# Turning the MoE input rows by DMA crossbar transfers instead of fp32 transposes on TensorE

## The chip, the cores and the metric

The kernel runs on one core of a Trainium2 chip. The metric is the device time of one execution in microseconds. The core has TensorE (PE), the vector engine (DVE), the scalar engine (ACT), GpSimd (POOL) and SyncE (SP), which issues most DMA transfers here.

## The reference, cut to what matters

Sixty-four sequences of 128 tokens go through an embedding, two transformer layers (width 256), a gated slot attention block and a mixture of experts (8 routed experts, 2 chosen for each token, and a shared expert). The change touches the input of the last block only:

```python
h = h + attn(_layernorm(h), ...)
xf = _layernorm(h).reshape(N, 256)                     # N = 8192
scores = softmax(xf @ router_w)                        # router_w is 256 x 8
topk_scores, topk_idx = top_k(scores, 2)
routed = sum over the chosen experts of score * down(silu(xf @ gate_w) * (xf @ up_w))
shared = (silu(xf @ shared_gate_w) * (xf @ shared_up_w)) @ shared_down_w
h = h + shared + routed
```

## The kernel before, in words

**Two stages.** The first stage takes the sequences two at a time (32 groups, G = 2, 256 tokens each) through everything up to the router. At its end each group's normalised rows are scattered in fp32 to a table `xs_by_expert` in memory, ordered by expert, and the same rows, turned so that features lie on partitions and split into an fp16 high and an fp16 low half, are stored as `x_pairs` for the shared expert. The second stage (`later_stages_*`, from line 803) gathers the rows by expert in 71 tiles, turns them on PE and computes the routed experts and what is left of the shared one. Ten groups of the shared expert (`early`) are done in the first stage already.

**Numbers.** Big products run as three fp16 passes: high x high, high x low and low x high (`passes`, line 541). Some smaller ones run in fp32, the router's products among them.

**The order.** Every step of a group has a row in a table: its name with the engine's letter (P for PE, A for ACT, D for DVE, G for POOL, S for SP), a cost in us, the rows that it comes after, and rows of earlier groups that must be gone (buffers). `schedule` (line 196) plays these tables through and picks, engine by engine, the row that can begin first; among those that can begin at once it takes the lowest due time, which is `PACE * g - rest[at]`: 16 times the group's number less the longest path of costs and hops still ahead of the row. Shared expert rows have due times of 10,000 and more, so they fill holes. The resulting order is fixed in the program of each engine; an engine waits at a row until its semaphores allow it. PSUM's eight banks are given out by the same planner (`OPENS`, `SHUTS`).

**The tail of a group**, in order: `w/P` (the attention's last projection, on PE, line 1353), `res./D` (residual sum into HO, line 1845), `keep_h/S` (store of HO, then the clearing of one 2 MB part of the expert rows, lines 1131 and 1138), `fstat/D`, `froot/G`, `fnorm/D` (normalised rows into XN, fp32, line 1701), `mx/P` (four fp32 transposes of 128x128 into a bank, helper at line 1212), `mx/A` (two copies of the bank: XF in fp32 at line 1538 and the high half of XP in fp16), `mx/D` (low half of XP, line 1859), `keep_x/S` (store of XP, line 1135), `router/P` (four fp32 products of 128 tokens with 8 columns, helper at line 1184; each shows as two instructions), `router/D`, `rexp/A`, `choice/D`, `rank/P` (two fp16 products of 16 columns that count tokens, lines 1374 and 1375), `rank/D`, `scat/G` (four indirect transfers of XN to `xs_by_expert`, line 1654) and `gates/D`. XN, XF and XP exist once: `fnorm/D` of the next group waits until the scatter has landed.

Of the kernel before, what the change touches and what calls it, by code (L numbers as in the profile page):

```python
# [13 lines left out]
P = 128  # L14
G = 2
# [72 lines left out]
def slot_rows():  # L88
    rows = []

    def row(at, us, after=(), gone=()):
        rows.append((at, us, list(after), [(x, 1) if isinstance(x, str) else x for x in gone]))

    row("nstat/D", 1.5, ["o3.1/G"], ["norm/D"])
    row("nroot/G", .85, ["nstat/D"], ["norm/D"])
    row("norm/D", .85, ["nroot/G"], ["gx/P"])
    row("gx/P", .45, ["norm/D"])
    row("gx/A", .62, ["gx/P"], ["q/P", "k/P", "fv0/P", "fv1/P"])
    row("gx/D", .74, ["gx/A"])
    for n in "qk":  # L100
        row(n + "/P", 1.35, ["gx/D"])
        row(n + "/A", .63, [n + "/P"], [n + "/D"])
        row(n + "/D", .72, [n + "/A"], ["score/P"])
    for n in ("fv0", "fv1"):
        row(n + "/P", 1.35, ["gx/D"])
        row(n + "/A", .85, [n + "/P"], ["g/D", n + "/D"])
        row(n + "/D", .87, [n + "/A"], ["decay/P", "gexp/A", ("o/P", NVB)])
    row("lnf/A", 3.9, ["fv0/A", "fv1/A"])
    row("g/D", .72, ["lnf/A", "fv0/D", "fv1/D"])
    row("gexp/A", .66, ["g/D"], ["st/P", "gz/P"])  # L110
    row("decay/P", 1.0, ["g/D"])
    row("decay/D", .7, ["decay/P"], ["gp/P"])
    row("dexp/A", 1.3, ["decay/D"], ["slots/D"])
    row("slots/D", .7, ["dexp/A", "gexp/A"])
    row("st/P", .45, ["slots/D"])
    row("st/A", .62, ["st/P"], ["vs/P"])
    row("score/P", 1.1, ["q/D", "k/D"])
    for n in ("A0", "A1"):
        row(n + "/D", .7, ["score/P"], ["gz/P"])
    row("gz/P", 1.85, ["A0/D", "A1/D", "slots/D"])  # L120
    row("gz/D", .72, ["gz/P", "dexp/A"], ["pp/D", "zsum/D"])
    row("zmax/D", 1.9, ["gz/D"])
    row("zexp/A", .66, ["zmax/D"])
    row("pp/D", .7, ["zexp/A"])
    row("gp/P", .45, ["pp/D"])
    row("gp/A", .62, ["gp/P"], ["vs/P"])
    row("vs/P", 1.1, ["gp/A", "st/A"])
    for n in ("B0", "B1"):
        row(n + "/D", .7, ["vs/P"], ["o/P"])
    row("zsum/D", .95, ["zexp/A"], ["o/D"])  # L130
    row("o/P", 1.85, ["B0/D", "B1/D"])
    row("o/D", .72, ["o/P", "zsum/D"], ["ot/P", "ssq/A"])
    row("otanh/A", .66, ["o/D"], ["osw/D"])
    row("osw/D", .72, ["otanh/A"])
    row("ssq/A", 1.3, ["osw/D"], ["root/D"])
    row("ot/P", .45, ["osw/D"])
    row("ot/A", .62, ["ot/P"], ["w/P"])
    row("ot/D", .74, ["ot/A"])
    row("root/D", .2, ["ssq/A"], ["root/G"])
    row("root/G", .85, ["root/D"], ["res./D"])  # L140
    row("w/P", 1.35, ["ot/D"])
    row("res./D", 1.0, ["w/P", "root/G"], ["fnorm/D", "keep_h/S"])
    row("keep_h/S", 2.5, ["res./D"])
    row("fstat/D", 1.5, ["res./D"], ["fnorm/D"])
    row("froot/G", .85, ["fstat/D"], ["fnorm/D"])
    row("fnorm/D", .85, ["froot/G"], ["mx/P", "scat/G"])
    row("mx/P", .45, ["fnorm/D"])
    row("mx/A", 1.25, ["mx/P"], ["router/P", "keep_x/S"])
    row("mx/D", .74, ["mx/A"])
    row("keep_x/S", 2.5, ["mx/D"])  # L150
    row("router/P", .95, ["mx/A"])
    row("router/D", 1.15, ["router/P"], ["rexp/A", "gates/D"])
    row("rexp/A", .25, ["router/D"])
    row("choice/D", .6, ["router/D"], ["rank/P"])
    row("rank/P", .3, ["choice/D"])
    row("rank/D", 1.35, ["rank/P"], ["scat/G"])
    row("scat/G", 6.0, ["rank/D", "fnorm/D"])
    row("gates/D", .6, ["rexp/A"])
    return rows
# [26 lines left out]
OPENS |= {f"{n}/P": [n] for n in ("gx", "q", "k", "fv0", "fv1", "st", "gz", "gp", "o", "ot", "w", "mx")}  # L186
# [4 lines left out]
SHUTS |= {"decay/D": "D", "st/A": "st", "gp/A": "gp", "res./D": "w", "mx/A": "mx", "router/D": "rl", "rank/D": "rk"}  # L191
# [79 lines left out]
def build(nc, x, emb, pos, wq, wk, wv, wo, wup, bup, wdown, bdown, ga, ba, gm, bm,  # L271
# [21 lines left out]
    with ExitStack() as ctx:  # L293
# [16 lines left out]
        rw = sb("rw", [P, KB, NE])  # L310

# [116 lines left out]
        PPT, XF = (feat(cut()) for _ in range(2))  # L428
# [33 lines left out]
        s_shi = sem("setup_hi_made")  # L462
        s_slo = sem("setup_lo_made")
        s_rawt = sem("raw_transposed")
        stage_full = [sem(f"expert_stage_full{n}") for n in range(NSTAGE)]
        stage_high = sem("expert_high_made")
        stage_low = sem("expert_low_made")
# [26 lines left out]
        xm_ready = sem("moe_x_ready")  # L494
# [3 lines left out]
        xn_ready = sem("moe_x_normed")  # L498
# [71 lines left out]
        def wait_staged(eng):  # L570
            eng.wait_ge(stage_low, 3 * NX)
            for n in range(NEW):
                eng.wait_ge(wt_stored[n], 16 * len(range(n, NX, NEW)))
# [11 lines left out]

        steps = [0]
# [13 lines left out]
        with nc.Block() as block:  # L600
# [73 lines left out]
            def _(dve):  # L674
# [18 lines left out]
                link(dve.tensor_scalar(nws[:, 1], nwc[:, 1], WS, None, ALU.mult))  # L693
                dve.wait_ge(s_sfull, 1)
                link(dve.tensor_copy(idx[:, 0:SEQS], bank[0][:, 0:SEQS]))

# [429 lines left out]
        with nc.Block() as block:  # L1126
            @block.sync
            def _(sp):
# [3 lines left out]

                def keep_x(g):
                    sp.wait_ge(xm_ready, g + 1)
                    sp.dma_start(xpd[g], XP.rearrange("p a k t -> p (a k t)")).then_inc(xp_stored, 16)
# [5 lines left out]
                def keep_weights(e):  # L1141
                    sp.wait_ge(stage_low, 3 * e + 3)
                    sp.dma_start(wtab[e * P:(e + 1) * P, :],
                                 EW[e % NEW].rearrange("p w a k d -> p (w a k d)")).then_inc(wt_stored[e % NEW], 16)

                for n in range(NSTAGE, 3 * NX):
                    sp.wait_ge(stage_low, n - NSTAGE + 1)
                    load_expert(sp, n)
                    if n % 3 == 2:
                        keep_weights(n // 3 - 1)  # L1150
                keep_weights(NX - 1)
                clear(0)
                for at, g in ORDER:
                    if at == "keep_h/S":
                        keep_h(g)
                        if g + 1 < NG:
                            sp.wait_ge(xs_zeroed, 16 * (g + 1))
                            clear(g + 1)
                    elif at == "keep_x/S":
# [6 lines left out]
                    elif at == "eload/S":  # L1166
                        sp.wait_ge(xp_stored, 16 * (g + 1))
                        sp.wait_ge(ho_stored, 16 * (g + 1))
                        if g >= NHB:
                            sp.wait_ge(*filled(g - NHB, "eu1"))  # L1170
                            sp.wait_ge(es_stored, 16 * (g - NHB + 1))
                        sp.dma_start(XPB[g % NHB].rearrange("p a k t -> p (a k t)"), xpd[g]).then_inc(ex_ready[g % NHB], 16)
                        sp.dma_start(flat(HB[g % NHB]), hd[g]).then_inc(ex_ready[g % NHB], 16)
                    elif at == "estore/S":
                        sp.wait_ge(*taken(g, "ey"))
                        sp.dma_start(ad[g], flat(HB[g % NHB])).then_inc(es_stored, 16)
                later_stages_sp(sp)

            @block.tensor
            def _(pe):  # L1180
# [178 lines left out]
                def moe(g, n, stem):  # L1359
                    if stem == "mx":  # L1360
                        pe.wait_ge(xn_ready, g + 1)
                        turn(g, XN, n)
                    elif stem == "router":
                        pe.wait_ge(*taken(g, "mx"))
                        vacant(g, "rl")
                        for j in range(G):
                            i = products(ps(g, "rl")[:, j * NE:(j + 1) * NE],
                                         [(XF[:, k, j * P:(j + 1) * P], rw[:, k]) for k in range(KB)])
# [34 lines left out]
                def do(g, n, stem, l, q):  # L1403
# [4 lines left out]
                    elif stem in ("mx", "router", "rank"):  # L1408
                        moe(g, n, stem)
                    else:  # L1410
                        slot(g, n, stem, q)
# [5 lines left out]
            def _(act):  # L1417
# [115 lines left out]
                def moe(g, n, stem):  # L1533
                    if stem == "mx":
                        after(xp_stored, 16 * g)
                        past(g - 1, "rl")
                        act.wait_ge(*filled(g, n))
                        act.activation(flat(XF), ps(g, n)[:], ACT.Copy)
                        take(g, n, flat(XP[:, 0]))
# [18 lines left out]
                def do(g, n, stem, l, q):  # L1558
                    if stem in ("et", "eh"):
                        early(g, n, stem, q)  # L1560
                    elif stem == "stage":
# [3 lines left out]
                        act.activation(expert_half(g, 0), STAGE[g % NSTAGE], ACT.Copy, scale=WS).then_inc(stage_high, 1)  # L1565
                    elif l is not None:
                        layer(g, n, stem, l, q)
                    elif stem in ("mx", "rexp"):
# [8 lines left out]
            def _(pool):  # L1577
# [62 lines left out]
                def do(g, n, stem, l, q):  # L1640
# [6 lines left out]
                    elif stem == "scat":  # L1647
                        pool.wait_ge(xs_zeroed, 16 * g + 16)
                        pool.wait_ge(slot_ready, g + 1)
                        pool.wait_ge(xn_ready, g + 1)  # L1650
# [10 lines left out]
            def _(dve):  # L1661
# [94 lines left out]
                def slot(g, n, stem, q):  # L1756
# [94 lines left out]
                    elif stem == "fnorm":  # L1851
                        past(g - 1, "mx")
# [3 lines left out]
                def moe(g, n, stem):  # L1856
                    if stem == "mx":
                        dve.wait_ge(*taken(g, n))
                        dve.tensor_tensor(flat(XP[:, 1]), flat(XF), flat(XP[:, 0]), ALU.subtract).then_inc(xm_ready, 1)
                    elif stem == "router":  # L1860
                        dve.wait_ge(*filled(g, "rl"))
                        release(g, "rl", dve.tensor_copy(lg[:], ps(g, "rl")[:, 0:G * NE].rearrange("p (j e) -> p j e", j=G)))
# [58 lines left out]
                def do(g, n, stem, l, q):  # L1921
# [4 lines left out]
                    elif stem == "stage":  # L1926
                        dve.wait_ge(stage_high, g + 1)
                        dve.scalar_tensor_tensor(expert_half(g, 1), STAGE[g % NSTAGE], WS, expert_half(g, 0),
                                                 ALU.mult, ALU.subtract).then_inc(stage_low, 1)
                    elif l is not None:  # L1930
                        layer(g, n, stem, l, q)
                    elif stem in ("mx", "router", "choice", "rank", "gates"):
# [34 lines left out]
```

## Time and profile before

| | us |
|---|---|
| median of 3 runs | 2286.23 |
| lowest and highest | 2285.64, 2286.94 |
| the profiled execution | 2284.49 |
| its span, first to last instruction | 2282.4 |
| busy: PE, DVE, ACT, POOL | 2152.0, 1765.2, 1371.3, 1506.6 |

The profile is of one execution. The first stage runs to about 1770 us, the second from there to the end. In timelines, consecutive instructions of one line are merged to one row with their count; PE's ends are modelled and reach into the next row, so the distance of two starts says how long a group holds PE. A releaser behind an arrow is what ended an engine's idle time.

### The profile page before, as it was taken

The page shows a single profiled execution, that of the slowest core. Times are in us where ns is not written, and L with a number is a line of the kernel's source. Part 1 is how long each engine was busy: PE and PEld are TensorE (multiplying, and loading weights), DVE is VectorE, ACT ScalarE, POOL GpSimd, SP SyncE. Part 2 cuts the span into 40 slices and gives each one's busy share as a digit, 9 for nine tenths or more (in the row PEclk, how much of TensorE's full clock was granted, in tenths as well). Part 3 has the DMA queues.
Part 4 walks back from the last instruction along what each step waited for, and adds up shares of the span by engine and source line. Part 5 has one row for each costly group of instructions (what it writes and reads, how often), then busy time and mean ns, then how long its engine had stood idle before and what let it go on. Part 6 is the DMA issues. An engine that isn't in the chain of part 4 may idle for free. (4 is left out here: it accounts for less than half of the span.)

```text
span 2282.4 us, 52030 instructions
## 1 busy us (share of the span) xinstructions
PE 2152.0 (94%) x18981; PEld 1894.2 (83%) x18981; DVE 1765.2 (77%) x4217; ACT 1371.3 (60%) x3091; POOL 1506.6 (66%) x1349
## 2 busy tenths in 40 slices
PE   3389999999999999999999999999997999999998
PEld 2278888888888888888888888888786888888887
DVE  3456788888888888888888888889887566665777
ACT  3456676666766666766667766666642455554555
POOL 0277867777767777677777677766412566664776
PEclk9599999999999999999999999999998999999999
DMA  6800011122211123111222111123343655744775
GB/s 178 308 11 10 11 48 66 61 71 87 82 66 61 62 74 103 64 64 61 68 82 89 66 61 61 66 98 126 112 160 132 202 173 172 252 129 112 220 219 185
DMA packets 135867, 243.71 MB, mean 107 GB/s; under 512 B 22848, under 2 KB 63744, under 8 KB 135616
## 3 DMA queue, kind: packets, MB, share of 16 engines
q1 hardware_dynamic: 98736, 157.87, 19.7%
q0 software_dynamic: 32400, 81.06, 12.0%
q8 instruction: 155, 2.54, 0.5%
q10 hardware_dynamic: 4480, 1.46, 0.4%
q14 instruction: 96, 0.79, 0.1%
HBM read 137.55 MB, written 138.15 MB: 121 GB/s over the span
## 5 line engine op out<-in xcount | busy, mean ns | idle before, releaser
L1472 ACT ACTIVATE arena<-bank,bupc 128x256 f32<-128x256 f32 (+1 forms) x1024 | 391.5, 489 | 167.1 <-PE bank L1184 165.2
L1274 PE MATMUL bank<-Wdn,arena 128*128 128x256 f16 x3072 | 369.8, 274 | 1.0 <-DVE arena L1744 1.0
L1184 PE MATMUL bank<-arena,Wup 128*128 128x256 f16 x3072 | 363.0, 273 | 3.8 <-DVE arena L1706 3.8
L1184 PEld LDWEIGHTS bank<-arena,Wup 128*128 128x128 f16 x3072 | 300.0, 98 | 39.2 <-DVE arena L1706 3.1
L1274 PEld LDWEIGHTS bank<-Wdn,arena 128*128 128x128 f16 x3072 | 297.1, 99 | 38.7 <-DVE arena L1744 1.3
L891 PE MATMUL bank<-arena 128*128 128x256 f16 x2760 | 320.3, 273 | 7.6 <-DMA arena<-x_pairs 6.5
L1593 POOL TENSOR_SCALAR arena<-arena,mv_o,rstd_o 128x256 f32<-128x256 f32 x128 | 182.8, 1432 | 210.1 <-issue 200.7
L891 PEld LDWEIGHTS bank<-arena 128*128 128x128 f16 x2760 | 269.0, 98 | 40.8 <-DMA arena<-x_pairs 9.1
L1428 ACT ACTIVATE arena<-bank 128x512 f32<-128x512 f32 (+2 forms) x352 | 196.7, 562 | 101.6 <-PE bank L1184 58.5
L1744 DVE TENSOR_TENSOR arena<-arena 128x512 f16<-128x512 f32 x256 | 185.5, 733 | 49.9 <-ACT arena L1472 48.3
L1654 POOL DMA_INDIRECT xs_by_expert<-arena,cur x128 | 127.5, 996 | 95.0 <-issue 66.7
L1212 PE MATMUL bank<-ident,arena 128*128 128x128 f32 x1152 | 161.9, 276 | 25.7 <-DVE arena L1712 18.3
L856 POOL DMA_INDIRECT arena<-xs_by_expert,ridx x142 | 134.9, 950 | 73.5 <-issue 42.7
L1600 POOL TENSOR_TENSOR arena<-arena,gb 128x512 f32<-128x512 f32 x128 | 178.1, 1392 | 7.8
L1593 POOL TENSOR_SCALAR arena<-arena,mv_m,rstd_m 128x256 f32<-128x256 f32 x128 | 175.1, 1378 | 5.6 <-POOL rstd_m L1586 5.5
L1604 POOL TENSOR_TENSOR arena<-arena,gb 128x512 f32<-128x512 f32 x128 | 174.6, 1364 | 5.3
L941 PE MATMUL bank<-arena 128*128 128x256 f16 x1380 | 169.6, 273 | 5.9 <-DVE arena L1028 5.9
L882 POOL DMA_INDIRECT arena<-y_by_slot,yidx x128 | 134.1, 1048 | 61.4 <-issue 38.7
L975 ACT ACTIVATE arena<-arena 128x512 f16<-128x512 f32 x115 | 72.5, 630 | 168.8 <-DVE arena L1023 168.4
L1212 PEld LDWEIGHTS bank<-ident,arena 128*128 128x128 f32 x1152 | 134.3, 142 | 36.5 <-DVE arena L1712 19.4
L941 PEld LDWEIGHTS bank<-arena 128*128 128x128 f16 x1380 | 134.5, 98 | 22.6 <-DVE arena L1028 6.7
L1028 DVE TENSOR_TENSOR arena<-arena 128x512 f16<-128x512 f32 x115 | 79.6, 692 | 85.2 <-ACT arena L975 85.2
(217 smaller groups left out, 4685.6 us busy)
## 6 DMA issues: line engine op xcount, KB each, us to landing
xs_by_expert<-zero SPq DMA_DIRECT2D x32, 2048.0 KB, 7.9
y_by_slot<-arena SPq DMA_DIRECT2D x71, 256.0 KB, 2.3
h_rows<-arena SPq DMA_DIRECT2D x32, 256.0 KB, 2.1
x_pairs<-arena SPq DMA_DIRECT2D x32, 256.0 KB, 2.0
arena<-x_pairs SPq DMA_DIRECT2D x32, 256.0 KB, 4.7
arena<-h_rows SPq DMA_DIRECT2D x32, 256.0 KB, 5.0
out<-arena SPq DMA_DIRECT2D x32, 256.0 KB, 2.8
expert_weights<-arena SPq DMA_DIRECT2D x10, 768.0 KB, 5.1
```

Source lines behind the costliest of these rows:

```text
L856: pool.indirect_dma_start(XR[i % NXR][:, j], None, xs, bass.IndirectOffsetOnAxis(ridx[:, i, j:j + 1], 0)).then_inc(xr_ready[i % NXR], 16)
L891: i = pe.matmul(dst, lhs, rhs, start=(n == 0), stop=(n == len(pairs) - 1))
L941: i = pe.matmul(bank[6 + use % 2][:, j * D:(j + 1) * D], h[:, c, k, j * P:(j + 1) * P], w[:, 2, a, k], start=opens and q == 0, stop=shuts ...
L1184: i = pe.matmul(dst, lhs, rhs, start=(n == 0), stop=(n == len(pairs) - 1))
L1212: i = pe.transpose(ps(g, name)[:, k * GT + j * P:k * GT + (j + 1) * P], src[:, j, k * P:(k + 1) * P], ident[:])
L1274: i = pe.matmul(ps(g, n)[:, j * D:(j + 1) * D], xa[:, k, j * P:(j + 1) * P], wa[:, k], start=q + j + k + p == 0, stop=q == 3 and j == G - ...
L1428: act.activation(dst, ps(g, name)[:] if src is None else src, ACT.Copy, **kw).then_inc(free[BANK[name, g]], 1)
L1472: i = act.activation(dst[:, m], ps(g, n)[:, m * GT:(m + 1) * GT], ACT.Relu, scale=IWS, bias=bupc[:, l, 2 * q + m:2 * q + m + 1])
L1593: i = pool.tensor_scalar(dst[:, j], src[:, j], mv[:, j, 0:1], rstd[:, j:j + 1], ALU.subtract, ALU.mult)
L1600: pool.tensor_tensor(dst, dst, gb[:, l, n:n + 1].to_broadcast([P, G, D]), ALU.mult).then_inc(pool_step, 1)
L1604: pool.tensor_tensor(dst, dst, gb[:, l, n:n + 1].to_broadcast([P, G, D]), ALU.add).then_inc(sem, 1)
L1744: dve.tensor_tensor(flat(AP[l][(4 * g + q) % NAP][:, 1]), flat(RT[l][q % 2]), flat(AP[l][(4 * g + q) % NAP][:, 0]), ALU.subtract).then_inc ...
```

## The change: what it does

The rows are split before they are turned. DVE still writes the normalised rows in fp32 to XN. Then ACT casts them to fp16 as the high half (`mh/A`) and DVE subtracts to get the low half (`ml/D`), both by token in a new buffer XNP that takes XF's place. SP issues two crossbar transfers for each group (`mt/S`, `turn_x`), one for each sequence, of 128 partitions x 512 fp16 elements each, from XNP into XP. The router reads XP's halves and the router's weights, split and scaled by 64 in the setup (`rwp`), as 12 fp16 products for each group in place of four fp32 ones; DVE scales the logits back as it copies them. The bank `mx` and its row on PE are gone. The scatter stays fp32, and the second stage still turns its rows on PE. Two staging semaphores are merged with those of the setup, and a shared expert's load waits for all stores of that kind issued so far. The core of the diff:

```diff
-    row("fnorm/D", .85, ["froot/G"], ["mx/P", "scat/G"])
-    row("mx/P", .45, ["fnorm/D"])
-    row("mx/A", 1.25, ["mx/P"], ["router/P", "keep_x/S"])
-    row("mx/D", .74, ["mx/A"])
-    row("keep_x/S", 2.5, ["mx/D"])
-    row("router/P", .95, ["mx/A"])
+    row("fnorm/D", .85, ["froot/G"], ["ml/D", "scat/G"])
+    row("mh/A", .62, ["fnorm/D"], ["mt/S"])
+    row("ml/D", 1.1, ["mh/A"])
+    row("mt/S", 3.0, ["ml/D"], ["router/P", "keep_x/S"])
+    row("keep_x/S", 2.5, ["mt/S"])
+    row("router/P", .7, ["mt/S"])
...
-        PPT, XF = (feat(cut()) for _ in range(2))
+        PPT = feat(cut())
+        XNP = cut().bitcast(F16).rearrange("p (j a d) -> p j a d", j=G, a=2)
...
+                dve.tensor_scalar(rwp[:, 0], rw[:], WS, None, ALU.mult)
                 dve.wait_ge(s_sfull, 1)
                 link(dve.tensor_copy(idx[:, 0:SEQS], bank[0][:, 0:SEQS]))
+                dve.scalar_tensor_tensor(rwp[:, 1], rw[:], WS, rwp[:, 0], ALU.mult, ALU.subtract)
...
+                def turn_x(g):
+                    if g:
+                        sp.wait_ge(*filled(g - 1, "rl"))
+                        sp.wait_ge(xp_stored, 16 * g)
+                    sp.wait_ge(xn_ready, 2 * g + 2)
+                    for j in range(G):
+                        sp.dma_start(XP[:, :, :, j * P:(j + 1) * P].rearrange("p a k t -> p (a k) t"),
+                                     XNP[:, j].rearrange("p a d -> p (a d)"), transpose=True).then_inc(xm_ready, 16)
+
                 def keep_x(g):
-                    sp.wait_ge(xm_ready, g + 1)
+                    sp.wait_ge(xm_ready, 16 * G * (g + 1))
...
-                            sp.wait_ge(es_stored, 16 * (g - NHB + 1))
+                            sp.wait_ge(es_stored, 16 * kept[0])
...
-                    if stem == "mx":
-                        pe.wait_ge(xn_ready, g + 1)
-                        turn(g, XN, n)
-                    elif stem == "router":
-                        pe.wait_ge(*taken(g, "mx"))
+                    if stem == "router":
+                        pe.wait_ge(xm_ready, 16 * G * (g + 1))
                         vacant(g, "rl")
                         for j in range(G):
-                            i = products(ps(g, "rl")[:, j * NE:(j + 1) * NE],
-                                         [(XF[:, k, j * P:(j + 1) * P], rw[:, k]) for k in range(KB)])
+                            i = by_token(ps(g, "rl")[:, j * NE:(j + 1) * NE], both(rwp), both(XP), j)
...
-                    if stem == "mx":
-                        after(xp_stored, 16 * g)
-                        past(g - 1, "rl")
-                        act.wait_ge(*filled(g, n))
-                        act.activation(flat(XF), ps(g, n)[:], ACT.Copy)
-                        take(g, n, flat(XP[:, 0]))
+                    if stem == "mh":
+                        after(xm_ready, 16 * G * g)
+                        act.wait_ge(xn_ready, 2 * g + 1)
+                        act.activation(XNP[:, :, 0], XN, ACT.Copy).then_inc(mh_made, 1)
...
-                        pool.wait_ge(xn_ready, g + 1)
+                        pool.wait_ge(xn_ready, 2 * g + 1)
...
-                        past(g - 1, "mx")
+                        after(xn_ready, 2 * g)
                         after(xs_stored, 16 * G * 2 * g)
                         apply(g, "f", HO, XN, xn_ready)
...
-                    if stem == "mx":
-                        dve.wait_ge(*taken(g, n))
-                        dve.tensor_tensor(flat(XP[:, 1]), flat(XF), flat(XP[:, 0]), ALU.subtract).then_inc(xm_ready, 1)
+                    if stem == "ml":
+                        dve.wait_ge(mh_made, g + 1)
+                        dve.tensor_tensor(XNP[:, :, 1], XN, XNP[:, :, 0], ALU.subtract).then_inc(xn_ready, 1)
                     elif stem == "router":
                         dve.wait_ge(*filled(g, "rl"))
-                        release(g, "rl", dve.tensor_copy(lg[:], ps(g, "rl")[:, 0:G * NE].rearrange("p (j e) -> p j e", j=G)))
+                        release(g, "rl", dve.tensor_scalar(lg[:], ps(g, "rl")[:, 0:G * NE].rearrange("p (j e) -> p j e", j=G),
+                                                           IWS, None, ALU.mult))
...
-                        dve.wait_ge(stage_high, g + 1)
+                        dve.wait_ge(s_shi, NSET + g + 1)
```

## Rows read from the trace of the kernel before

**Rows 1.** The page: busy us by engine, and PE's granted clock in 40 slices.

```profile
PE 2152.0 (94%) x18981; PEld 1894.2 (83%) x18981; DVE 1765.2 (77%) x4217; ACT 1371.3 (60%) x3091; POOL 1506.6 (66%) x1349
...
PEclk9599999999999999999999999999998999999999
```

**Rows 2.** Stretches: us, busy PE, PEld, DVE, ACT, POOL; PEclk, DMA share, GB/s.

```profile
600.00:800.00 200.00, 200.00 (x1786) 177.49 (x1785) 174.34 (x463) 133.85 (x321) 151.36 (x130) 1.00 0.21 71
...
1700.00:1800.00 100.00, 83.58 (x705) 71.23 (x703) 69.05 (x160) 30.38 (x57) 36.62 (x37) 0.93 0.47 154
```

**Rows 3.** Waits of PE from 200 to 1500 us: total, times, longest.

```profile
PE bank L1212 <- POOL arena L1604: 2.1, 2, 1.4
PE bank L1184 <- DVE arena L1706: 1.7, 1, 1.7
```

**Rows 4.** Timeline of PE, slot 13 and the next `w`: start, length, work.

```profile
947.57 1.47 PE L1184 MATMUL bank<-Wao,arena 128*128 128x256 f16 x12
...
965.63 0.60 PE L1212 MATMUL bank<-ident,arena 128*128 128x128 f32 x4
966.07 2.78 PE L1184 MATMUL bank<-arena,Wup 128*128 128x256 f16 x24
...
976.31 0.95 PE L1184 MATMUL bank<-rw,arena 128*128 128x8 f32 x8
977.12 2.78 PE L1184 MATMUL bank<-arena,Wup 128*128 128x256 f16 x24
...
995.81 1.47 PE L1184 MATMUL bank<-Wao,arena 128*128 128x256 f16 x12
```

**Rows 5.** PE around `rank` of slot 13, and the weight loads of that form.

```profile
985.73 0.17 PE L1374 MATMUL bank<-member,strict 128*128 128x16 f16 x1
985.76 0.17 PE L1375 MATMUL bank<-member,ones 128*128 128x16 f16 x1
985.78 1.47 PE L1274 MATMUL bank<-Wdn,arena 128*128 128x256 f16 x12
...
L1374 PEld LDWEIGHTS bank<-member,strict 128*128 128x128 f16 x24 | 2.3, 98 | 0.3
```

**Rows 6.** Timelines of DVE and ACT, tail of slot 13.

```profile
955.93 0.73 DVE L1701 TENSOR_SCALAR arena<-arena,mv_f,rstd_f 128x256 f32<-128x256 f32 x2
...
968.13 0.69 DVE L1859 TENSOR_TENSOR arena<-arena 128x512 f16<-128x512 f32 x1
...
967.04 0.57 ACT L1538 ACTIVATE arena<-bank 128x512 f32<-128x512 f32 x1
```

**Rows 7.** Timelines of POOL (slot 13's scatter) and DVE (slot 14's normalisation).

```profile
992.20 1.00 POOL L1654 DMA_INDIRECT xs_by_expert<-arena,cur  x1 [0.30 <-issue]
...
996.07 0.97 POOL L1654 DMA_INDIRECT xs_by_expert<-arena,cur  x1 [0.30 <-issue]
...
1004.17 0.73 DVE L1701 TENSOR_SCALAR arena<-arena,mv_f,rstd_f 128x256 f32<-128x256 f32 x2
```

**Rows 8.** SP's timeline; DMA issues: count, KB each, median us to landing.

```profile
952.53 0.43 SPq L1138 DMA_DIRECT2D xs_by_expert<-zero  x1
...
xs_by_expert<-zero SPq DMA_DIRECT2D x32, 2048.0 KB, 7.9
...
x_pairs<-arena SPq DMA_DIRECT2D x32, 256.0 KB, 2.0
...
xs_by_expert<-arena,cur POOLq DMA_INDIRECT x128, 2.4
...
bupc<-in_L_tok_bup ACTq DMA_DIRECT2D x2, 4.0 KB, 13.7
```

**Rows 9.** Timelines of DVE and PE where the first stage ends.

```profile
1715.04 0.74 DVE L1701 TENSOR_SCALAR arena<-arena,mv_f,rstd_f 128x256 f32<-128x256 f32 x2 [1.14 <-DMA xs_by_expert<-arena,cur]
...
1718.94 0.96 PE L1184 MATMUL bank<-rw,arena 128*128 128x8 f32 x8
...
1756.47 2.72 PE L1184 MATMUL bank<-arena 128*128 128x256 f16 x12 [5.17 <-issue]
```

More of the change, by code:

```diff
@@ L185 @@
 OPENS |= {f"dn0.{l}/P": [f"dn.{l}"] for l in range(2)}
-OPENS |= {f"{n}/P": [n] for n in ("gx", "q", "k", "fv0", "fv1", "st", "gz", "gp", "o", "ot", "w", "mx")}
+OPENS |= {f"{n}/P": [n] for n in ("gx", "q", "k", "fv0", "fv1", "st", "gz", "gp", "o", "ot", "w")}
 OPENS |= {f"{n}{b}/P": [f"{n}{b}"] for b in range(2) for n in ("eg", "eu")} | {"ed0/P": ["ey"]}
@@ L190 @@
 SHUTS |= {f"{n}/D": n for n in ("gx", "q", "k", "fv0", "fv1", "A0", "A1", "gz", "B0", "B1", "o", "ot")}
-SHUTS |= {"decay/D": "D", "st/A": "st", "gp/A": "gp", "res./D": "w", "mx/A": "mx", "router/D": "rl", "rank/D": "rk"}
+SHUTS |= {"decay/D": "D", "st/A": "st", "gp/A": "gp", "res./D": "w", "router/D": "rl", "rank/D": "rk"}
 SHUTS |= {"el0/D": "eg0", "em0/D": "eu0", "el1/D": "eg1", "em1/D": "eu1", "ey/D": "ey"}
@@ L310, in build @@
         rw = sb("rw", [P, KB, NE])
+        rwp = sb("rwp", [P, 2, KB, NE], F16)
         ident = sb("ident", [P, P])
@@ L461, in build @@
         s_sfull = sem("setup_bank_full")
-        s_shi = sem("setup_hi_made")
-        s_slo = sem("setup_lo_made")
+        s_shi = sem("weight_high_made")
+        s_slo = sem("weight_low_made")
         s_rawt = sem("raw_transposed")
         stage_full = [sem(f"expert_stage_full{n}") for n in range(NSTAGE)]
-        stage_high = sem("expert_high_made")
-        stage_low = sem("expert_low_made")
         full = [sem(f"bank_full{b}") for b in range(8)]
@@ L493, in build @@
         sq_ready = sem("squares_summed")
-        xm_ready = sem("moe_x_ready")
+        mh_made = sem("moe_x_high_made")
+        xm_ready = sem("moe_x_turned")
         ho_stored = sem("h_stored")
@@ L497, in build @@
         wt_stored = [sem(f"weights_stored{n}") for n in range(NEW)]
-        xn_ready = sem("moe_x_normed")
+        xn_ready = sem("moe_x_normed_and_halved")
         xs_zeroed = sem("rows_zeroed")
@@ L570, in wait_staged @@
         def wait_staged(eng):
-            eng.wait_ge(stage_low, 3 * NX)
+            eng.wait_ge(s_slo, NSET + 3 * NX)
             for n in range(NEW):
@@ L584, in att_dst @@
             return Wao[:, a, k]
+        NSET = 4 * NL + 5
         steps = [0]
@@ L1141, in keep_weights @@
                 def keep_weights(e):
-                    sp.wait_ge(stage_low, 3 * e + 3)
+                    sp.wait_ge(s_slo, NSET + 3 * e + 3)
                     sp.dma_start(wtab[e * P:(e + 1) * P, :],
@@ L1146, in _ @@
                 for n in range(NSTAGE, 3 * NX):
-                    sp.wait_ge(stage_low, n - NSTAGE + 1)
+                    sp.wait_ge(s_slo, NSET + n - NSTAGE + 1)
                     load_expert(sp, n)
@@ L1152, in _ @@
                 clear(0)
+                kept = [0]
                 for at, g in ORDER:
@@ L1158, in _ @@
                             clear(g + 1)
+                    elif at == "mt/S":
+                        turn_x(g)
                     elif at == "keep_x/S":
@@ L1176, in _ @@
                         sp.dma_start(ad[g], flat(HB[g % NHB])).then_inc(es_stored, 16)
+                        kept[0] += 1
                 later_stages_sp(sp)
@@ L1407, in do @@
                         early(g, n, stem, q)
-                    elif stem in ("mx", "router", "rank"):
+                    elif stem in ("router", "rank"):
                         moe(g, n, stem)
@@ L1564, in do @@
                             act.wait_ge(wt_stored[g // 3 % NEW], 16 * (g // 3 // NEW))
-                        act.activation(expert_half(g, 0), STAGE[g % NSTAGE], ACT.Copy, scale=WS).then_inc(stage_high, 1)
+                        act.activation(expert_half(g, 0), STAGE[g % NSTAGE], ACT.Copy, scale=WS).then_inc(s_shi, 1)
                     elif l is not None:
                         layer(g, n, stem, l, q)
-                    elif stem in ("mx", "rexp"):
+                    elif stem in ("mh", "rexp"):
                         moe(g, n, stem)
@@ L1926, in do @@
                     elif stem == "stage":
-                        dve.wait_ge(stage_high, g + 1)
+                        dve.wait_ge(s_shi, NSET + g + 1)
                         dve.scalar_tensor_tensor(expert_half(g, 1), STAGE[g % NSTAGE], WS, expert_half(g, 0),
-                                                 ALU.mult, ALU.subtract).then_inc(stage_low, 1)
+                                                 ALU.mult, ALU.subtract).then_inc(s_slo, 1)
                     elif l is not None:
                         layer(g, n, stem, l, q)
-                    elif stem in ("mx", "router", "choice", "rank", "gates"):
+                    elif stem in ("ml", "router", "choice", "rank", "gates"):
                         moe(g, n, stem)
```

## The prediction

> **What bounds the kernel now.** I read the page's busy shares first: TensorE (PE) leads with 94% of the span at nearly full granted clock [rows 1]. A mean says little here, so the next view is the table by stretches [rows 2]: from 600 to 800 us, the steady part of the first stage, PE is busy for the whole 200 us, the vector engine (DVE) for 174.34, the scalar engine (ACT) for 133.85; from 1700 to 1800, where one stage hands over to the next, PE is busy for only 83.58 of 100. The waits of PE confirm it: between 200 and 1500 us there are two rows with 3.8 us in all [rows 3]. So in the first stage PE is the bound, and its own work is the currency: an instruction taken off PE is worth its place in PE's queue, and what other engines lose costs nothing until PE has to wait. The second thing to see is how the tail of a group (two sequences; I call it a slot) is strung out. In slot 13 the projection `w` starts at 947.57, the turning of the normalised rows at 965.63, the router's products at 976.31 [rows 4], the scatter at 992.20 [rows 7]; the normalisation was done at 956.6 [rows 6]. The turning waited 9 us after its input, and the router 8.7 us after its copy. Nothing was late: the planner gives each row a due time, 16 per slot less the longest path still ahead, and the tail has the least ahead. One slot is 48.24 us (`w` at 947.57 and at 995.81 [rows 4]; the normalisations lie as far apart [rows 6, 7]).
>
> **PE's terms.** Removed in each of 32 slots: four fp32 transposes, which hold the queue from 965.63 to 966.07, 0.44 us, and the fp32 router products, eight instructions from 976.31 to 977.12, 0.81 us [rows 4]. Together 1.25 us, 40.0 us over 32 slots. Added: 12 fp16 products with 128x128 weights and 8 columns (2 halves of a slot x 2 blocks x 3 passes). No such row exists. From below, the two counting products of `rank` (fp16, 128x128 weights, 16 columns) start at 985.73 and 985.76 and the next group's at 985.78: 0.03 us each [rows 5]. From above, if each had to wait for the whole of its weight load, 98 ns [rows 5]. That is 0.36 to 1.18 us a slot, 11.5 to 37.6 us in all. I take 0.03, as rank's form is almost the same one. PE's gain: 40.0 - 11.5 = 28.5 us, and 2.4 at the dear end.
>
> **ACT, DVE, POOL.** ACT loses two copies out of a bank (the first at 967.04, 0.57 [rows 6]) and gets one cast of 512 columns, about 0.6: nothing, as it has idle time [rows 2]. DVE swaps one fp32 subtraction of 512 columns (0.69, at 968.13 [rows 6]) for the same subtraction with its result in strided halves; the scaled copy of 16 logits replaces a plain one; two tiny operations in the setup lie under the loads. I cost these at nothing, under PE's 200 of 200; without that cover they would be at most 0.1 us a slot. POOL issues the same four scatters and waits for the same normalised rows. The renamed staging semaphores only count on from the setup's numbers, in the same order: nothing. A bank less is held, which only loosens the plan.
>
> **SP and the transfers.** SP issues two transfers more a slot, 0.43 us each going by the issue of the clearing [rows 8], 0.9 us on a queue that sleeps most of a slot. They stand behind the 2 MB clearing of the expert rows (7.9 us to land [rows 8]); it is issued right after `keep_h`, at 952.53 in slot 13 [rows 8], so it has landed by about 960.4. `turn_x` waits first for the router of the slot before and its pair store, both long done, then for DVE's subtraction; behind it on SP are `keep_x`, which now waits for the landing, `keep_h` of the next slot tens of us later, and the shared expert's loads and stores. These loads now wait for every store issued so far and not for one three back, which costs about a landing, 2 us, ten times, off PE's path while other work is there. How long the two crossbar transfers take is not in this trace. The lower bound is the plain pair store of the same 256 KB, 2.0 us; the upper is the load of 4 KB in single elements, 13.7 us [rows 8], with its queueing. I take 4.0 us for the pair: two transfers, each with the 2.0 of the nearest row.
>
> **Is that hidden?** In the steady part, yes. From the planner's costs, `router/P` has 11.61 ahead of it before and 11.36 after; `w/P` has 20.59 before and, with the new steps (.62, 1.1, 3.0 and hops for .45 and 1.25), 23.38 after. Their distance in due time grows from 8.98 to 12.02. In the trace 8.98 stands for 28.7 us (947.57 to 976.31 [rows 4]), so 12.02 stands for about 38.4: the router moves some 9.7 us later, relative to `w`. The rows are normalised 9 us after `w` starts. But XN is one buffer: the scatter now begins at about 44.6 + 9.7 = 54.3 us after `w` and holds XN for its four issues (992.20 to 997.04 [rows 7]) and 2.4 us to land [rows 8], till 61.8, which is 13.6 us into the next slot, where the normalisation now starts at 8.4 (1004.17 less 995.81, the next `w` [rows 4, 7]). It slips by about 5 us. Of the 29 us from normalised rows to router about 24 are left; 1.4 go to cast and subtraction and some to DVE's queue, so I count 20 us of room for the transfers, five times my estimate. **At the end of the stage** it is not hidden. There the last normalisation (1715.04) waited 1.14 us for the scatter of slot 30, and the router follows at 1718.94 [rows 9]: 3.25 us after the rows are there. New: 0.6 + 0.7 + 0.43 + 4.0 us, 5.7, so 2.5 more. As slot 31 stands on slot 30's scatter, this is paid twice: 5 us. The shared expert's filler work after it still waits for loads (5.17 us before 1756.47 [rows 9]), and may take some of this up or add a little.
>
> **A rule against the change.** The row shows four transposes on PE in 0.44 us, 0.11 each [rows 4]. The Trainium skill, page "VectorE: DVE Perf Modes", section "The three transpose paths", gives 1309 ns for a 128x128 block by the DMA crossbar against 390 ns on TensorE, and its rules for kernel authors keep such a block on TensorE if PSUM will do. Eight blocks one after the other would be 10.5 us by that page, an estimate: still inside the 20 us, but twice 6.5 us more at the end of the stage, 2276 by it and 2263 by the rows. No run here shows the transfer yet.
>
> **Sum.** The profiled execution took 2284.49 us, its span 2282.4; the median of the runs is 2286.23, 1.74 above. 2284.5 - 28.5 + 5 = 2261.0; plus 1.7 for the median: 2262.7, so 2263.
>
> **Rivals.**
> A, the forecast: 2263. Its own range is 2252 (the handover costs nothing and the filler packs better) to 2277 (product at about 0.065 us, handover 5 to 7). 0.68.
> B, products are as dear as their weight loads: 2.4 gained, 5 lost: 2289, no difference that can be told. For it: the fp32 router products hold 0.1 us each. Against: rank's three starts. 0.07.
> C, slower: DVE blocks on XN. `fnorm` stands in DVE's queue right after the planned end of the scatter, which the plan gives 6.0 and the trace about 7.2 us [rows 7, 8]; all that DVE owes PE is queued behind it. If the wait of some 1.5 us reaches PE in each of 26 steady slots, 39 us come and 23.5 go: 2302. It decides from 0.9 us of PE wait a slot. Against it: DVE has 25 us idle in 200 [rows 2], 6 a slot, and PE's inputs lie ready for many us. 0.12.
> D, transfers need more than the 20 us of room, as they would if done element by element (then the change doesn't do what it says): at 25 us, 5 x 26 = 130 us of waits, 2393. Against it: the room is longer than any landing of [rows 8]. 0.04.
> E, transfers are slow but inside the room: at the upper bound of 13.7 us the last two slots pay 9.7 more each, 19: 2282, still faster. For it: turning two-byte elements is finer work than a plain copy of 2.0. Against: nothing but the nearest row. 0.09. The page named above stands nearer to this rival than to A.
>
> **How the numbers follow.** About 0.2% (4.6 us) is what a measurement of this kernel tells from no change. Faster by more: A and E, 0.77. Within it: B, 0.07. Slower: C and D, 0.16. A's own range with E and B holds some 8 in 10: 2252 to 2290.
>
> **What would show it.** Right: starts of the 12 router products about 0.03 us apart; PE still without waits from 200 to 1500; a slot of 47.4 us instead of 48.24; the router some 36 to 38 us after `w`; the transfers landing in 3 to 6 us. Handover: normalisation to router about 6 us in the last slot. Wrong: router rows of PE with idle time behind the crossbar transfers (D), idle of PE behind DVE with DVE idle at line 1701 behind the scatter (C), a product near 0.1 us (B), or a handover that grows by more than 10 us, where my term for the end of the stage would be what failed.

## The result

The changed kernel takes 2318.18 us (median of 4 runs, 2314.26 to 2321.72) against 2285.93 us of the kernel before (median of 4): a ratio of 1.0146, 95% interval 1.013 to 1.0162. It is slower by 32 us where 23 us less were forecast. The profiled execution, the longest of the four, took 2321.72 us with a span of 2320.0.

**Where the time went.** The first view is again the table by stretches of the kernel after; columns as in [rows 2].

```profile
600.00:800.00 200.00, 193.47 (x1742) 168.04 (x1741) 171.00 (x446) 129.94 (x315) 148.32 (x126) 1.00 0.24 75
...
1700.00:1800.00 100.00, 81.06 (x757) 70.45 (x756) 84.44 (x219) 30.10 (x60) 23.54 (x25) 0.94 0.45 149
```

PE was busy for all of the 200 us from 600 to 800 before; now 6.5 us of them are idle. The waits say who waited for whom: PE from 200 to 1500 us,

```profile
PE bank L1229 <- DVE arena L1792: 32.9, 23, 2.7
PE bank L1201 <- DVE arena L1717: 4.7, 22, 0.5
PE bank L1229 <- POOL arena L1615: 2.2, 2, 1.4
```

and DVE from 400 to 1400 us, 20 slots:

```profile
DVE arena L1712 <- DMA xs_by_expert<-arena,cur: 86.3, 20, 5.4
DVE arena L1746 <- PE bank L1270: 27.5, 41, 1.7
```

Line 1712 is the normalisation (1701 before). It waits for the scatter to land in each of 20 slots, 4.3 us a slot, where the kernel before had no such row in this stretch. The placing of the loss follows from the starts of `w` in slots 0 and 25 on PE's timeline, here of the kernel after:

```profile
322.55 1.47 PE L1201 MATMUL bank<-Wao,arena 128*128 128x256 f16 x12
...
1554.32 1.47 PE L1201 MATMUL bank<-Wao,arena 128*128 128x256 f16 x12
```

Before, they stood at 320.42 and 1522.94. So 2.1 us are lost before slot 0 and 29.3 us in the 25 slots after it: 1231.8 us against 1202.5. The second stage begins its first turning at 1806.76 (before 1772.44), 2.9 us lost on the way there, and lasts 3.3 us longer (513.2 against 510.0). Together 37.6 us, the difference of the two spans. The 2.1 us before slot 0 mean little: in the runs below, that `w` starts anywhere from 317.29 to 323.83. Nearly all of it is lost in the steady part, 1.17 us a slot.

**One slot.** PE's timeline, slot 13 and the next `w`, against [rows 4]:

```profile
962.96 1.47 PE L1201 MATMUL bank<-Wao,arena 128*128 128x256 f16 x12
...
974.74 1.04 PE L1229 MATMUL bank<-ident,arena 128*128 128x128 f32 x8
977.06 0.63 PE L1229 MATMUL bank<-ident,arena 128*128 128x128 f32 x4 [1.28 <-DVE arena L1792]
977.66 1.47 PE L1201 MATMUL bank<-arena,Wup 128*128 128x256 f16 x12
...
982.63 1.47 PE L1201 MATMUL bank<-arena,Wup 128*128 128x256 f16 x12
984.31 1.48 PE L1201 MATMUL bank<-arena,Wup 128*128 128x256 f16 x12 [0.20 <-DVE arena L1717]
...
999.24 2.78 PE L1201 MATMUL bank<-arena,Wup 128*128 128x256 f16 x24
1001.86 0.45 PE L1201 MATMUL bank<-rwp,arena 128*128 128x8 f16 x12
1002.17 1.47 PE L1291 MATMUL bank<-Wdn,arena 128*128 128x256 f16 x12
...
1012.24 1.47 PE L1201 MATMUL bank<-Wao,arena 128*128 128x256 f16 x12
```

The slot takes 49.28 us (962.96 to 1012.24) where it took 48.24. PE's own terms came out as hoped: the turning is gone (0.44), and the 12 router products hold PE from 1001.86 to 1002.17, 0.31 us for 0.81 before. That is 0.94 us less, so 47.3 us would be the slot without waits. The missing 2.0 us stand in two places: four transposes wait 1.28 us for DVE and then take 0.60 until the next start in place of 0.44, and a group of 12 products takes 1.68 us (982.63 to 984.31) in place of 1.31. That is 1.8 of the 2.0. Now DVE's timeline in the same slot:

```profile
970.40 0.62 DVE L1705 TENSOR_SCALAR vare_o<-mv_o 128x2 f32<-128x2 f32 x1
975.41 0.84 DVE L1712 TENSOR_SCALAR arena<-arena,mv_f,rstd_f 128x256 f32<-128x256 f32 x2 [4.39 <-DMA xs_by_expert<-arena,cur]
976.17 0.41 DVE L1791 TENSOR_SCALAR arena<-bank 128x256 f32<-128x256 f32 x1
976.51 0.41 DVE L1792 SCALAR_TENSOR_TENSOR arena<-arena,bank 128x256 f32<-128x256 f32 x1
```

DVE stood still for 4.39 us before the normalisation. The row behind it at 976.51 is of line 1792, the line that PE waited for in the list above, and ends at 976.92; PE's transposes go on at 977.06. POOL and SP say why the scatter landed so late. POOL:

```profile
964.13 1.07 POOL L1665 DMA_INDIRECT xs_by_expert<-arena,cur  x1 [1.26 <-issue]
...
968.04 0.96 POOL L1665 DMA_INDIRECT xs_by_expert<-arena,cur  x1 [0.31 <-issue]
```

SP, with the transfers of the change (SPq is SP's DMA queue):

```profile
966.27 0.32 SPq L1135 DMA_DIRECT2D h_rows<-arena  x1
966.63 1.18 SPq L1151 DMA_DIRECT2D xs_by_expert<-zero  x1
986.74 2.50 SPq L1143 DMA_TRANSPOSE arena<-arena  x2
990.48 0.33 SPq L1148 DMA_DIRECT2D x_pairs<-arena  x1
```

The scatter of slot 12 is issued from 964.13, 1.2 us after slot 13's `w`, and in its midst, at 966.63, SP issues the 2 MB clearing. The last scatter, issued at 968.04, lets the normalisation start at 975.41, 7.4 us later; in [rows 7, 8] the median landing was 2.4. The DMA issues of the kernel after, columns as in [rows 8]:

```profile
xs_by_expert<-zero SPq DMA_DIRECT2D x32, 2048.0 KB, 8.9
...
arena<-arena SPq DMA_TRANSPOSE x64, 2.5
```

The crossbar transfers land in 2.5 us. From the first issue (986.74) to the pair's store (990.48) it is 3.7 us, with the router 11 us further on. They never were late in the steady slots.

### The profile page after: what moved, and what is told of

It is laid out like the page before. It is cut to its first block, busy times and chain, and to the rows that moved or that the text cites. A ratio compares the mean times of both kernels' runs of the same rounds, so it can differ in the third digit from the quotient of the medians.

```text
span 2320.0 us, 52060 instructions
## 1 busy us (share of the span) xinstructions
PE 2141.6 (92%) x18981; PEld 1863.7 (80%) x18981; DVE 1782.2 (77%) x4219; ACT 1353.4 (58%) x3059; POOL 1511.6 (65%) x1349
## 4 chain that ended last, share of the span: by engine, by line
PE 37%; DVE 23%; DMA 11%; issue 11%; POOL 8%; ACT 1%; DVEq 0%; SPq 0%; POOLq 0%; ACTq 0%
PE bank L1201 14%; DMA xs_by_expert<-arena,cur 8%; PE bank L895 7%; POOL xs_by_expert L1665 4%; PE bank L945 4%; PE bank L1360 3%; DVE arena L1826 2%; POOL arena L886 2%; PE bank L1270 2%; PE bank L1291 2%; DVE arena L1755 1%; DVE arena L1816 1%; DVE arena L1717 1%; DMA arena<-xs_by_expert,ridx 1%; PE bank L904 1%
## 5 line engine op out<-in xcount | busy, mean ns | idle before, releaser
L1201 PE MATMUL bank<-arena,Wup 128*128 128x256 f16 x3072 | 371.2, 275 | 12.7 <-DVE arena L1717 12.7
L1441 ACT ACTIVATE arena<-bank 128x512 f32<-128x512 f32 (+1 forms) x320 | 177.7, 564 | 93.5 <-PE bank L1201 60.8
L1229 PE MATMUL bank<-ident,arena 128*128 128x128 f32 x1024 | 147.6, 277 | 60.8 <-DVE arena L1792 33.1
L1615 POOL TENSOR_TENSOR arena<-arena,gb 128x512 f32<-128x512 f32 x128 | 180.2, 1408 | 5.0
L1229 PEld LDWEIGHTS bank<-ident,arena 128*128 128x128 f32 x1024 | 118.8, 142 | 75.8 <-issue 40.2
L1611 POOL TENSOR_TENSOR arena<-arena,gb 128x512 f32<-128x512 f32 x128 | 164.4, 1285 | 8.1
```

What stands on the lines that cost most here:

```text
L1201: i = pe.matmul(dst, lhs, rhs, start=(n == 0), stop=(n == len(pairs) - 1))
L1229: i = pe.transpose(ps(g, name)[:, k * GT + j * P:k * GT + (j + 1) * P], src[:, j, k * P:(k + 1) * P], ident[:])
L1441: act.activation(dst, ps(g, name)[:] if src is None else src, ACT.Copy, **kw).then_inc(free[BANK[name, g]], 1)
L1615: pool.tensor_tensor(dst, dst, gb[:, l, n:n + 1].to_broadcast([P, G, D]), ALU.add).then_inc(sem, 1)
```

## The experiments

The theory after this reading, **XN**: the new due times put the router 10 us and the scatter 6 us further behind their `w`, so that the scatter runs past the next `w` and meets the clearing; the one buffer XN is held, and DVE's queue stands behind the normalisation. Rivals: the crossbar traffic disturbs others, or PE's new order is worse in itself.

**Same order, two buffers for the rows** (e2).

```diff
-    row("fnorm/D", .85, ["froot/G"], ["ml/D", "scat/G"])
+    row("fnorm/D", .85, ["froot/G"], ["ml/D", ("scat/G", 2)])
...
-        O, TO, HO, XN = (tok(cut()) for _ in range(4))
+        O, TO, HO = (tok(cut()) for _ in range(3))
+        XNS = [tok(cut()) for _ in range(2)]
...
-                        after(xs_stored, 16 * G * 2 * g)
+                        after(xs_stored, 16 * G * 2 * (g - 1))
```

> The changed kernel with its order untouched, but two buffers for the normalised rows in turn, so that the normalisation waits for the scatter two slots back. Theory XN: DVE's 4.3 us wait at the normalisation and PE's waits of 1.5 us a slot go, 25 slots x about 2 us = 50 us less than 2318: 2262 to 2272. Rival crossbar: 2312 to 2322. Rival order (PE's new order is worse in itself): 2300 to 2322.

Measured: 2258.42 us, ratio 0.9874 (0.9844 to 0.9904). PE's waits from 400 to 1400 us, 33.4 us in the changed kernel, shrink to one row,

```profile
PE bank L1202 <- DVE arena L1718: 0.4, 1, 0.4
```

and a slot is 47.3 us (`w` at 934.96 and 982.26). The planner gives the same order for every engine as in the changed kernel, the crossbar transfers are the same: both rivals fall, and some 60 us of the 2318 hang on one buffer.

**Clearing moved, one buffer** (e3). The edit takes the clearing from behind `keep_h` to behind `keep_x`:

```diff
                     if at == "keep_h/S":
                         keep_h(g)
-                        if g + 1 < NG:
-                            sp.wait_ge(xs_zeroed, 16 * (g + 1))
-                            clear(g + 1)
...
                     elif at == "keep_x/S":
                         keep_x(g)
+                        if g + 1 < NG:
+                            sp.wait_ge(xs_zeroed, 16 * (g + 1))
+                            clear(g + 1)
```

> The changed kernel with the 2 MB clearing issued behind keep_x, not behind keep_h. Theory XN with collision (the last scatters stand behind the 2 MB clearing, issued 2 to 3 us after the first of them, and land 7 us after their issue in place of 2.4): the scatter lands 2.4 to 3 us after its last issue, DVE's wait at the normalisation falls from 4.3 to under 1 us, and the time is 2262 to 2280. Theory XN without collision (the scatter is late by the order alone): the wait stays at 4 us, 2312 to 2322.

Measured: 2270.38 us, ratio 0.9931 (0.9912 to 0.995). The same stretch of its timelines, POOL's last scatter of a slot and DVE's normalisation:

```profile
943.80 0.96 POOL L1665 DMA_INDIRECT xs_by_expert<-arena,cur  x1 [0.30 <-issue]
...
946.70 0.72 DVE L1712 TENSOR_SCALAR arena<-arena,mv_f,rstd_f 128x256 f32<-128x256 f32 x2
```

2.9 us from the last scatter's issue to the normalisation in place of 7.4, and no idle time before it. DVE's wait there from 400 to 1400 us was 86.3 us in 20 slots; now it is

```profile
DVE arena L1712 <- DMA xs_by_expert<-arena,cur: 4.2, 5, 1.5
```

So the scatter was held up by the clearing, not late by its place alone. It stays 12 us above the two buffers. PE's waits without a releaser (`issue`) from 1450 us to the second stage are 14.8 us in its profile against 3.7 in that of e2, which is of that size; what makes them was not tried.

**The order shifted in the kernel before** (e4): no crossbar, no fp16 router, only an empty row in the planner's table.

```diff
     row("mx/A", 1.25, ["mx/P"], ["router/P", "keep_x/S"])
+    row("pause/S", 2.94, ["mx/A"])
...
-    row("router/P", .95, ["mx/A"])
+    row("router/P", .95, ["pause/S"])
```

> The kernel before, no crossbar transfer and no fp16 router, with an empty row of 2.94 us in the planner's table between the copy (mx/A) and the router, which puts router and scatter as much later in the order as the change did. Theory XN: DVE waits about 4 us a slot at the normalisation behind the scatter, PE waits 1.5 to 2 us a slot, and with no gain on PE the time is 2286 + 25 x 1.5 to 2.0 = 2320 to 2338. Rival crossbar: 2284 to 2290, as before.

Measured: 2345.23 us, ratio 1.0263 (1.0233 to 1.0294), some 7 us above the range of the theory; the slot is 49.9 us (`w` at 967.52 and 1017.46), 1.7 us longer than before. PE's waits from 400 to 1400 us:

```profile
PE bank L1185 <- DVE arena L1707: 29.7, 20, 1.9
```

PE waits for DVE once a slot, as in the changed kernel, with none of the change's instructions in the program. DVE's wait at the normalisation (line 1702 here) from 400 to 1400 us, POOL's last scatter of slot 12 and the normalisation of slot 13:

```profile
DVE arena L1702 <- issue: 56.0, 16, 4.2
...
973.33 0.96 POOL L1655 DMA_INDIRECT xs_by_expert<-arena,cur  x1 [0.30 <-issue]
...
980.29 1.23 DVE L1702 TENSOR_SCALAR arena<-arena,mv_f,rstd_f 128x256 f32<-128x256 f32 x2 [3.32 <-issue]
```

The profile names no releaser in 16 of these slots. The place, the 7.0 us after the last scatter's issue, the clearing issued amid the scatter (970.67), and e8 below, where the wait is gone, say that it is the same one. The range was passed by what it left out, the end of the stage: of the 54.0 us between the profiled spans, 39.9 lie between `w` of slots 0 and 25, and 13.1 between there and the second stage.

Then the same kernel with two buffers for the rows (e8, the edit of e2 on top):

> The kernel before with its order shifted by the empty row of 2.94 us (2345 us with one buffer), and with two buffers for the normalised rows. Theory XN: the shifted order costs nothing once the rows are not held: 2280 to 2292, slot of 48.2 us. Rival order (the later router hurts in itself): 2310 or more.

Measured: 2286.2 us, ratio 1.001 (0.9997 to 1.0023), slot 48.3 us. The order is that of e4, engine by engine. The later router costs nothing once the rows aren't held: the pair e4 and e8 shows a loss of the same size, 59 us, without the change.

**Plain copies in place of the crossbar** (e5).

```diff
-                        sp.dma_start(XP[:, :, :, j * P:(j + 1) * P].rearrange("p a k t -> p (a k) t"),
-                                     XNP[:, j].rearrange("p a d -> p (a d)"), transpose=True).then_inc(xm_ready, 16)
+                        sp.dma_start(XP[:, :, :, j * P:(j + 1) * P].rearrange("p a k t -> p (a k) t"),
+                                     XNP[:, j].rearrange("p a (k t) -> p (a k) t", k=KB)).then_inc(xm_ready, 16)
```

> The changed kernel with each crossbar transfer replaced by a plain copy of the same bytes between the same buffers; what it leaves out is the turning of the rows, so router and shared expert work on rows that aren't turned. Order and waits are untouched. Theory XN: the crossbar has no part in the loss, the 4 us wait at the normalisation stays, 2310 to 2322. Rival crossbar: the loss goes with the crossbar, under 2275.

Measured: 2307.44 us, ratio 1.0107 (1.0085 to 1.0129), below the range of the theory and far above the rival's. So it was run again (e10) beside the changed kernel (e9) on one chip:

> The changed kernel once more, beside the plain copies on the same chip, because the plain copies gave 2307 us where both theories had 2310 or more or under 2275. Theory XN: 2314 to 2322 again, with the 4 us wait at the normalisation.

> The plain copies once more, beside the changed kernel on the same chip; again it leaves out the turning. If the crossbar itself costs something, it is the difference of these two: theory XN puts it at 0 to 10 us (shorter issues on SP, 64 x 0.9 us, mostly beside other work, and the handover), rival crossbar at over 30.

Measured: 2316.87 us, ratio 1.0131 (1.0114 to 1.0148), for the change, and 2309.21 us, ratio 1.0104 (1.0087 to 1.0121), for the plain copies. DVE's wait at the normalisation from 400 to 1400 us, first the changed kernel (e9):

```profile
DVE arena L1712 <- DMA xs_by_expert<-arena,cur: 87.1, 20, 5.6
```

and the plain copies (e10):

```profile
DVE arena L1712 <- DMA xs_by_expert<-arena,cur: 87.1, 20, 5.3
```

The same wait stands in both. The changed kernel takes 7.7 us more than the one with plain copies; the intervals of the two ratios overlap, so this size is rough, and with the rows not turned the router also picks other experts, so the second stage works on other rows. Nothing of it lies in the steady slots: `w` of slots 0 and 25 stand 1231.1 us apart in e9 and 1231.9 in e10. From slot 25 to the second stage it is 250.1 against 245.7. It is no part of the 60 us, as e2 keeps the crossbar.

**Due times as before** (e1), by two lowered costs in the planner, one buffer:

```diff
-    row("ml/D", 1.1, ["mh/A"])
-    row("mt/S", 3.0, ["ml/D"], ["router/P", "keep_x/S"])
+    row("ml/D", .74, ["mh/A"])
+    row("mt/S", .57, ["ml/D"], ["router/P", "keep_x/S"])
```

> The changed kernel with two planner costs lowered (ml/D 1.1 to .74, mt/S 3.0 to .57), so that the path from the normalised rows to the router is as long for the planner as before; every instruction is kept, only the order moves. Theory XN (the normalisation waits in DVE's queue for the scatter of the slot before, because the new order put router and scatter some 9 us later): the scatter starts about 40 us after w, well before the next w, DVE waits less than 0.5 us a slot at the normalisation, a slot is 48.24 - 0.94 = 47.3 us, and the time is 2258 to 2266. Rival crossbar (the crossbar transfers disturb other transfers and engines): nothing changes, 2312 to 2322. Rival late transfers: PE waits at the router, as the room shrinks by 9 us, over 2325.

Measured: 2281.79 us, ratio 0.9991 (0.9974 to 1.0007). The steady part did what was expected (slot 47.3 us, no wait of PE from 400 to 1400 us), and still the total missed the range by 16 us. PE's waits from 1450 to 1860 us show where:

```profile
PE bank L1201 <- DMA arena<-arena: 14.7, 8, 6.0
PE bank L1201 <- issue: 7.9, 5, 2.5
PE bank L1408 <- DVE arena L1919: 6.8, 1, 6.8
PE bank L1408 <- DVE arena L1927: 4.2, 4, 1.6
```

The planner now took the transfers for 0.57 us, and in the last slots PE waits for them. The next kernel (e6) keeps the planned durations and changes the due times alone:

```diff
-            rest[at] = us[at] + max((way(f) + HOP[at[-1]] for f in follow[at] if f != "eload/S"), default=0.0)
+            rest[at] = {"ml/D": .74, "mt/S": .57}.get(at, us[at]) + max((way(f) + HOP[at[-1]] for f in follow[at] if f != "eload/S"), default=0.0)
```

> The changed kernel with its planned durations kept (ml/D 1.1, mt/S 3.0), but the due times worked out as if they were .74 and .57; one buffer of rows. In the lowered costs run the steady slots reached 47.3 us but PE waited 22 us in all at routers and shared products after 1450 us, and the time was 2282. Theory: that loss came from the planner's too short transfer, which put routers of the last slots right behind it; here the steady slots stay at 47.3 us and these waits fall under 8 us: 2258 to 2270. Rival: it came from the order of the last slots under these due times, 2276 to 2286 as before.

Measured: 2254.16 us, ratio 0.9872 (0.9853 to 0.9891), 3.8 us below the range. PE's waits in the same stretch:

```profile
PE bank L1408 <- DVE arena L1927: 7.8, 2, 6.4
PE bank L1201 <- issue: 3.7, 2, 2.9
PE bank L1201 <- DMA arena<-arena: 2.5, 2, 2.2
```

The wait for the transfers fell from 14.7 to 2.5 us and that without a releaser from 7.9 to 3.7. With two buffers as well (e7):

> The due times of the run above together with two buffers for the normalised rows. Theory: either of the two removes the whole wait at the normalisation, so both together give no more in the steady slots (47.3 us), 2256 to 2270, and differ from either alone only by how the end of the stage packs. Rival: some of the wait is left in either alone, and both together gain 10 us more.

Measured: 2253.14 us, ratio 0.9863 (0.9846 to 0.988), 3 us below its range and the same as e6 within the intervals. With the order of e6 unchanged, a second buffer adds nothing: the two remedies take away the same wait. Both of these kernels beat the one before by some 30 us; e6 does it with no memory.

## Why the prediction was wrong

**What bounds it.** Right: PE was the bound, and once its waits were gone its own terms decided the slot.

**PE's terms.** Right in kind, a little small: 0.026 us a product (0.31 for 12) where 0.03 was taken, 0.94 us a slot where 0.89 was. Over 32 slots that is 30 us; e7 gained 32.7.

**The transfers.** 3.7 us from the first issue to the pair's store, issues and landing together, against 0.9 + 4.0. The issue was too low (2.50 us for two, not 0.86) and the landing too high (2.5 each, behind each other's issue). Rival E falls. By the Trainium skill, page "VectorE: DVE Perf Modes", section "The three transpose paths", eight blocks in turn would take 10.5 us, an estimate; the trace does not agree, eight blocks took 3.7.

**The order.** `w` to router was forecast at 38.4 us and is 38.9 (962.96 to 1001.86). The scatter starts 50.5 us after its `w` (913.66 to 964.13), not 54.3. The normalisation slips by 4 us (12.4 us after `w`, 8.4 before); 5 were forecast. That these agree is luck: the last scatter is issued 5.1 us after the next `w` (962.96 to 968.04), and with the landing of 2.4 us that was reckoned with it would have been down at 7.5, before the 8.4 at which the normalisation stood anyway. A scatter forecast too late and a landing forecast too short made up for each other. (The forecast's own terms also give 61.5 us and not 61.8.)

**The step that failed** stands right behind this: "It slips by about 5 us" was used only to shorten the room of the transfers, from 29 to 24 us, and priced at nothing for PE. But the slip is idle time at the head of an in-order queue: whatever DVE owes PE next is late by as much, and PE loses what its slack doesn't cover. The kernel before showed that slack, in DVE's and PE's timelines behind the `w` at 995.81:

```profile
1005.48 0.68 DVE L1706 TENSOR_TENSOR arena<-bank,arena 128x512 f16<-128x512 f32 x1
...
1008.90 1.47 PE L1184 MATMUL bank<-arena,Wup 128*128 128x256 f16 x12
```

These halves are done at 1006.16 and PE reads them at 1008.90, 2.7 us of slack. In e4 the normalisation slips by 4.4 us; 1.7 are left, an estimate, and its slot grew by 1.7. In the changed kernel, 4 us of slip became 2.0 us of PE's time a slot, 1.3 us as a wait and most of the rest in the two groups that took longer, and 25 slots make 50 us. With the wait gone the times lie in the forecast's range: e2 has 2258, e6 2254, against 2263.

**A second miss in the same place.** The clearing was looked at only as something ahead of the new transfers ("so it has landed by about 960.4"). What mattered was the scatter of the slot before, which the new order moved past that clearing. From its last issue to the normalisation it is 7.4 us where 2.4 was the landing, and e3 shows that this made the wait: there the scatter also begins 1.2 us after the next `w` (939.89 after 938.73), and DVE waits 0.2 us a slot.

**Rival C** had the mechanism and the place, DVE blocked at line 1701 behind the scatter, but 0.12 as its chance. Its price was too small: 1.5 us a slot in 26 slots and 2302; the runs show 2.0. It took the landing of [rows 7, 8] for granted. "PE's inputs lie ready for many us" was an argument that held its chance down, and no row had been read for it: the row above shows 2.7 us. The new order also moved a row that PE waits for: the pair of lines 1780 and 1781 (1791 and 1792 now) stood right ahead of the normalisation before, at 1003.50 and 1003.85 with the normalisation at 1004.17, and stands right behind it now.

**The end of the stage.** 5 us were set for it, and in the changed kernel's order that was near. From `w` of slot 25 to the second stage it is 247.5 us in e2 (1497.67 to 1745.21) against 249.5 before: 2.0 less, where seven slots of 0.94 would be 6.6, so some 4.6 us are lost, an estimate. The way there was not the forecast one. In the last slot of the changed kernel, on DVE's and PE's timelines,

```profile
1762.46 0.73 DVE L1712 TENSOR_SCALAR arena<-arena,mv_f,rstd_f 128x256 f32<-128x256 f32 x2
...
1772.66 0.45 PE L1201 MATMUL bank<-rwp,arena 128*128 128x8 f16 x12
```

the router follows 9.5 us after the rows are there, where about 6 were forecast and 3.2 stood before. In the order of e7 the same stretch takes 243.6 us, and nothing is lost; why was not tried.

## What to carry to other kernels

When a step is given a longer path in a planner, everything downstream of it moves as a block: for each buffer that this block releases, compare the new release with the next slot's claim, and list what its transfers now stand behind in the DMA queues. If the claim waits, price the wait for the whole in-order queue behind it, not for the step alone. A planner needs the true duration to place a wait and may want another number to rank work; e1 and e6 have the same due times, differ only in the planned durations, and lie some 27 us apart.

## What the hardware showed beyond this

The issue of one crossbar transfer of 128 KB holds SP's queue for 1.25 us (2.50 for two), against 0.65 for a plain copy of the same bytes (1.29 for two, e10), and it lands in 2.5 us. An indirect scatter of 128 rows of 1 KB, which lands in 2.4 us in the kernel before (median), kept the next step waiting until 7.4 us after its issue with a 2 MB write issued 1.4 us ahead of it on another queue, nearly as long as that write takes to land (8.9 us). With the write moved some 20 us away (e3), the next step began 2.9 us after the issue.
